# Graph 1's gates and scores in parts of 384 and 128 nodes instead of two halves

## The chip, the cores and the metric

The kernel runs on the 8 cores of one Trainium2 chip. Each core works on two graphs of its own and nothing passes between cores. The metric is the device time of the slowest core, in microseconds (us).

A core has these engines: TensorE (PE in the profile; its weight loads are listed apart as PEld), VectorE (DVE), ScalarE (ACT), GpSimd (POOL) and SyncE (SP, which issues transfers). They run on their own and wait for one another by semaphores. TensorE writes into PSUM, which has eight banks of 512 float columns on 128 partitions.

## The reference

For each graph (512 nodes, 128 features) there are two layers with a residual sum and a layer norm after each. Cut to what matters here:

```python
# layer 0: convolution over nodes, message passing, GRU gate
gi = concat(x_conv, x_nmp) @ w_ih.T + b_ih          # 256 -> 3 x 128
gh = x @ w_hh.T + b_hh                              # 128 -> 3 x 128
r = sigmoid(gi_r + gh_r)
z = sigmoid(gi_z + gh_z)
n = tanh(gi_n + r * gh_n)
x = layernorm(x + (1 - z) * n + z * x)
# layer 1: graph attention over all pairs of nodes
zz = x @ W.T + bW
e = leaky_relu(ai[:, None] + aj[None, :])           # ai, aj: one number per node, from zz
att = softmax(where(adj > 0, e, -9e15) with a sink)
x = layernorm(x + att @ zz)
```

The gates work on nodes one by one. The scores e need aj of every node at once: row i of e holds ai of node i and aj of all 512 nodes.

## The kernel before

Feature-major layout in layer 0: a [128 x 512] tile holds 128 features on partitions and the graph's 512 nodes as columns. Every matrix product of the gates is made of products of a rounded ("high") and a rest ("low") half in the type fp32r: `three` issues three products for the hidden part, `by_high` and `by_low` three more for each input. From the transposition of y on, the layout turns to node-major: four chunks of 128 nodes.

Each engine runs one list of steps written out by hand at the end of its block, so the order of work on an engine is the order of those calls, and the waits in each function are semaphores. There is no scheduler.

Graph 0 is worked on in one part. Graph 1 is the last of the two, and from its gates on it is worked on in two parts listed in `PARTS`: before, nodes 0 to 255 (k = 1) and 256 to 511 (k = 2). For each part k the steps are:

- On TensorE `rz_hidden`, `rz_messages` and `conv_rz` sum up the gates r and z in PSUM (six products each), then `n_sum` and `conv_n` sum up n (three products each). The order is: `rz_hidden(2)`, `rz_messages(2)`, `rz_hidden(1)`, `rz_messages(1)`, `conv_rz(1)`, `conv_rz(2)`, `n_sum(1)`, `conv_n(1)`, `n_sum(2)`, `conv_n(2)`. `rz_hidden(1)` writes bank `B_R`, which held the convolution, and so waits until DVE has read it (`conv_sum_done`). `conv_rz` waits for the convolution's two halves `xc` (ACT) and `xc_low` (DVE).
- ACT takes `r_gate` and `z_gate` (L550, L559) out of PSUM, DVE makes q1, `x_part` (L871) and q2, ACT `n_gate` (L567), DVE two products and the sum `y` (L882).
- TensorE transposes y (`y_turn`, L1323) and multiplies it by W (`z_product`, L1336). DVE takes the norm's moments (L888, L896), POOL the power -1/2 of the variance (`norm_scale`, L367: one column per chunk of 128 nodes), and DVE then makes `z_att` (L916) and z (L1022).
- TensorE spreads aj of the part over all partitions by transposing a broadcast column. `aj_ahead` (L1345) does so for part 1 into a bank of its own, `aj_everywhere` (L1358) for both parts into the bank that all four score rows read. ACT makes the leaky scores: for rows 0 and 1 the columns of part 1 early (`leaky_ahead`, L640) and those of part 2 afterwards (`leaky_rest`, L646), and rows 2 and 3 whole (L633).

Around these steps stands work of graph 0: between the gates and `y_turn(1)` TensorE transposes graph 0's attention (`p_turn(0, ...)`, L1380, 16 transpositions), and between `aj_ahead` and the first `p_turn(1, ...)` it multiplies graph 0's attention by z (L1393). After that, for each of graph 1's score rows, DVE masks (L1045), ACT takes the exponential (L582), TensorE transposes, DVE or ACT copies out of PSUM, TensorE multiplies; then come the norm, the output and the store.

Of the kernel before, what the change touches and what calls it, by code (L numbers as in the profile page):

```python
# [21 lines left out]
ACT = mybir.ActivationFunctionType  # L22
# [4 lines left out]
def resnorm_kernel(nc, xT_dram, adj_dram, adjT_dram, w_dram, cols_dram, rows_dram, out_dram, TAPS, SE):  # L27
    G, D, N = xT_dram.shape
    P = 128
    C = N // P  # L30
    EVEN, ODD = TAPS // 2 + 1, TAPS // 2
    PAD = TAPS // 2
    HALF = N // 2
# [7 lines left out]
    MASKED = -9e15  # L41


    PARTS = [(g, 0, N) for g in range(G - 1)] + [(G - 1, 0, HALF), (G - 1, HALF, N)]

    parts_to = [sum(p[0] <= g for p in PARTS) for g in range(G)]

    parts_of = [[k for k, p in enumerate(PARTS) if p[0] == g] for g in range(G)]

    def nodes(k):  # L50
        return slice(PARTS[k][1], PARTS[k][2])

    def chunks(k):
        return range(PARTS[k][1] // P, PARTS[k][2] // P)

    ctx = ExitStack()
    with ctx:
# [3 lines left out]
        def sem(name):  # L61
# [12 lines left out]
        leaked, scores = (raw[:, k * C * WITH_SINK:(k + 1) * C * WITH_SINK].rearrange("p (c n) -> p c n", c=C)  # L74
                          for k in range(2))
# [14 lines left out]
        FAR, HH = 2 * NEAR, EVEN + ODD  # L90
        TAP_SUM = HH + 3
        IH_CONV, IH_MSG = 0, 3
# [36 lines left out]
        xc_low, xn_low = sb("xc_low", [P, N], F32R), sb("xn_low", [P, N], F32R)  # L129
# [11 lines left out]
        AJ, AI = 0, 1  # L141
        z_att = sb("z_att", [P, C, 2])
# [9 lines left out]
        B_R, B_Z, B_IN, B_HN, B_A, B_B, B_C, B_D = [  # L152
            ctx.enter_context(nc.psum_tensor(f"bank{k}", [P, N], F32)) for k in range(8)]
        B_CONV = B_R


        RZ = [(B_R[:], B_Z[:])] * (G - 1) + [(B_R[:, 0:HALF], B_R[:, HALF:N]), (B_Z[:, 0:HALF], B_Z[:, HALF:N])]
        N_BANK = [B_IN] * (G - 1) + [B_A, B_B]
        HN_BANK = [B_HN] * (G - 1) + [B_B]
        CONV1_BANK = [B_B] * (G - 1) + [B_C]  # L160
        MSG_BANK = [(B_A, B_D)] * (G - 1) + [(B_D, B_C)]
        Y_BANK = [B_C] * (G - 1) + [B_R, B_Z]
        Z_BANK = [(B_D, B_D, B_Z, B_Z)] * (G - 1) + [(B_A, B_A, B_B, B_B)]
        AJ_BANK = [B_IN] * G
        P_BANK = [(B_C, B_D, B_IN, B_Z)] * (G - 1) + [(B_C, B_A, B_R, B_C)]
        LAST_HALF = B_A
        AJ_AHEAD = B_D

        def out_chunk(g, c):

            if g < G - 1:
                return B_HN[:, c * D:(c + 1) * D]
            bank, at = ((B_B, D + 2), (B_D, D), (B_IN, 3 * D), (B_Z, 3 * D))[c]
            return bank[:, at:at + D]

        def chunk(ap, c, width=P):
            return ap[:, c * width:(c + 1) * width]
# [2 lines left out]
            return b[:, 0:2 * AUG].rearrange("p (c f) -> p c f", c=2)  # L180

        def z_chunk(g, c):
            return chunk(Z_BANK[g][c], c % 2, D + 2)


        SPLITS = (("sums", TAP_SUM, TAP_SUM + ODD), ("near", 0, FAR), ("far", FAR, HH),
# [13 lines left out]
        def raw_of(name):  # L200
# [29 lines left out]
        s = {n: sem(n) for n in (  # L230

            "h_even_done xh_done0 xh_done1 xl_done0 xl_done1 x_shifted_done conv1_mm h1_done h_diff_done hho_done hlo_done hhd_done "
            "hld_done msg_mm msg_raw_done msg_done uv_sh uv_sl uv_squares uv_sum1 uv_sum "
            "uv_sqh uv_sql uv_squares_done uv_terms_done uv_mm U_done V_done dist_mm E_done AT_done0 AT_done1 AT_done2 AT_done3 "
            "shared_mm x_shared_done conv2_mm conv_sum_done xc_done xc_low_done nmp_mm xn_done xn_low_done "
            "hn_mm rz_mm n_mm "

            "ghb_done tr_done tz_done q1_done q2_done nn_done x_part_done n_part_done y_done "
# [44 lines left out]
        def _(pool):  # L283
# [78 lines left out]
            def norm_scale(k):  # L362

                g, cs = PARTS[k][0], slice(chunks(k)[0], chunks(k)[-1] + 1)
                pool.wait_ge(s["mv_done"], k + 1)
# [95 lines left out]
        def _(act):  # L461
# [82 lines left out]
            def r_gate(k):  # L544
                g, at = PARTS[k][0], nodes(k)
                act.wait_ge(s["rz_mm"], k + 1)
                act.wait_ge(gru_ready, 1)
                if g:
                    act.wait_ge(s["q1_done"], parts_to[g - 1])
                act.activation(tr[:, at], RZ[k][0], ACT.Tanh, bias=gru_half[:, 0:1], scale=0.5).then_inc(s["tr_done"], 1)  # L550

# [84 lines left out]
            def leaky_ahead(c):  # L636

                act.wait_ge(s["aj_ahead_mm"], 1)
                act.wait_ge(s["z_att_done"], parts_of[G - 1][0] + 1)
                act.activation(leaked[:, c, 0:HALF], AJ_AHEAD[:, 0:HALF], ACT.Prelu, bias=z_att[:, c, AI:AI + 1],  # L640
                               scale=1.0, alpha=ALPHA)

            def leaky_rest(c):

                act.wait_ge(s["aj_mm"], parts_to[G - 1])
                act.activation(leaked[:, c, HALF:N], AJ_BANK[G - 1][:, HALF:N], ACT.Prelu, bias=z_att[:, c, AI:AI + 1],  # L646
                               scale=1.0, alpha=ALPHA).then_inc(s["leaky_done"], 1)

            def seed_from_y(c):
# [93 lines left out]
        def _(dve):  # L743
# [176 lines left out]
            def seed(c):  # L920

                g = G - 1
                k = parts_of[g][c // 2]
                dve.wait_ge(s["den_folded"], c + 1)
                if c == 0:
                    dve.wait_ge(s["z_mm"], len(PARTS))
                if c == 1:
                    dve.wait_ge(s["leaky_done"], C * g + 2)
                if c == 2:
                    dve.wait_ge(s["leaky_done"], C * (g + 1))  # L930
                dve.wait_ge(s["mv_done"], k + 1)
                dve.tensor_scalar(out_chunk(g, c), chunk(Y_BANK[k], c), mv[:, c, 0:1], scale_den[:, c:c + 1],
                                  ALU.subtract, ALU.mult).then_inc(s["x1_seeded1"], 1)
# [240 lines left out]
        def _(pe):  # L1174
            def three(out, w, r, start, stop):

                pe.matmul(out, w[0], r[0], start=start, stop=False)  # L1177
                pe.matmul(out, w[0], r[1], start=False, stop=False)  # L1178
                return pe.matmul(out, w[1], r[0], start=False, stop=stop)  # L1179
# [6 lines left out]
            def by_low(out, k, low, stop):  # L1186
                return pe.matmul(out, gate_wh[:, k, :], low, start=False, stop=stop)  # L1187

            def weight(k):
                return wh[:, k, :], wl[:, k, :]  # L1190

            def x_parts(g):
                return xh[:, g, :], xl[:, g, :]
# [71 lines left out]
            def rz_hidden(k, gates):  # L1265

                g, at = PARTS[k][0], nodes(k)
                pe.wait_ge(split["hh"], 1)
                pe.wait_ge(s[f"xl_done{g}"], 1)
                for a in gates:  # L1270
                    if RZ[k][a].tensor.name == B_R.name:
                        pe.wait_ge(s["conv_sum_done"], g + 1)
                    else:
                        pe.wait_ge(s["x_shared_done"], g + 1)
                        if g:
                            pe.wait_ge(s["z_done0"], 1)
                    three(RZ[k][a], weight(HH + a), [p[:, at] for p in x_parts(g)], a == 0 or g < G - 1, False)

            def rz_messages(k, gates):

# [3 lines left out]
                for a in gates:  # L1284
                    by_high(RZ[k][a], IH_MSG + a, xn[:, at], False)
                pe.wait_ge(s["xn_low_done"], g + 1)
# [5 lines left out]
            def conv_rz(k):  # L1292

                g, at = PARTS[k][0], nodes(k)
                pe.wait_ge(gates_split, 1)
                pe.wait_ge(s["xc_done"], g + 1)
                for a in (0, 1):
                    by_high(RZ[k][a], IH_CONV + a, xc[:, at], False)
                pe.wait_ge(s["xc_low_done"], g + 1)
                for a in (0, 1):  # L1300
                    last = by_low(RZ[k][a], IH_CONV + a, xc_low[:, at], g == G - 1 and a > 0)
                if g == G - 1:
                    last.then_inc(s["rz_mm"], 1)

# [56 lines left out]
            def p_turn(g, c):  # L1361

                i = C * g + c
                pe.wait_ge(s["p_done"], i + 1)
                if g and c == 2:
                    pe.wait_ge(s["x1_seeded1"], 2)
                if g and c == 3:
                    pe.wait_ge(s["pT_done0"], g + 1)
                pe.wait_ge(s[f"z_done{g}"], len(parts_of[g]))
                if not g and c in (0, 3):  # L1370
                    pe.wait_ge(s["x1_seeded0"], C)
                if not g and c == 3:
                    pe.wait_ge(s["tz_done"], len(PARTS))
                if g and c == 0:
                    pe.wait_ge(s["pT_done0"], g)
                for m in range(C):
                    if (g, c, m) == (G - 1, C - 1, C // 2):
                        pe.wait_ge(s["pT_done1"], g + 1)
                    bank = LAST_HALF if (g, c) == (G - 1, C - 1) and m >= C // 2 else P_BANK[g][c]
                    last = pe.transpose(chunk(bank, m), scores[:, c, m * P:(m + 1) * P], ident[:])  # L1380
                last.then_inc(s["pT_mm"], 1)
# [239 lines left out]
```

## Time and profile before

| | |
|---|---|
| median of 3 runs | 76.38 us (76.21 to 76.64) |
| the profiled execution's own time | 76.44 us |
| its span, first to last instruction, slowest core | 74.6 us |
| spans of the 8 cores | 74.1 to 74.6 us |
| PE busy | 67.2 us, 90% of the span |
| PEld busy | 54.5 us, 73% |
| DVE busy | 54.3 us, 73% |
| ACT busy | 42.8 us, 57% |
| POOL busy | 24.7 us, 33% |

The profiled execution took 76.44 us by the same clock as the runs, 0.06 us above their median; 1.84 us of it lie outside the span. Busy times of different engines overlap. A matmul's row gives its start and how long it took from end to end; consecutive matmuls overlap in the array, so what one costs in a full stream is the distance between starts, not the length in the row.

### The profile page before, as it was taken

Reading aid. Unit: us, or ns where it says so; the run is one execution under the profiler, and the core shown is the slowest. Engines: PE = TensorE matmul, PEld = TensorE weight load, DVE = VectorE, ACT = ScalarE, POOL = GpSimd, SP = SyncE. Lnnn points to the kernel's source line nnn. Section 1 sums busy time; section 2 is a strip of 40 time slices with the busy share of each in tenths; the row PEclk is TensorE's granted clock in tenths of the full one; section 3 lists DMA queues with packets and bytes.
Section 4 is the critical chain, followed back from the end, with each engine's and each line's share of the span. In section 5 each row is a group of like instructions: output and inputs, shape, how many; then the busy total and the mean of one; then the engine's idle time right before and its main releaser. Section 6 shows DMA issues by size and latency. Waiting matters only on the chain.

```text
span 74.6 us, 1429 instructions; the slowest of 8 cores (74.1 to 74.6 us)
## 1 busy us (share of the span) xinstructions
PE 67.2 (90%) x424; PEld 54.5 (73%) x424; DVE 54.3 (73%) x154; ACT 42.8 (57%) x84; POOL 24.7 (33%) x61
## 2 busy tenths in 40 slices
PE   3999997999999999999999999999999999999000
PEld 1336675689994586889999944999999897899000
DVE  5203849969999999969988679344299869998900
ACT  0635574299490094579333084989569299943600
POOL 5164981009999456000003300010000701119600
PEclk9999999999999999999999999999999999999985
DMA  1888989999999300000000000000000000000081
GB/s 15 238 166 256 250 221 354 337 263 352 331 338 308 132 4 0 0 0 0 4 0 9 0 4 0 0 0 0 0 9 0 0 0 4 0 0 0 0 246 35
DMA packets 4633, 7.24 MB, mean 97 GB/s; under 512 B 401, under 2 KB 1810, under 8 KB 4626
## 3 DMA queue, kind: packets, MB, share of 16 engines
q1 hardware_dynamic: 3952, 6.88, 30.9%
q10 hardware_dynamic: 674, 0.27, 1.4%
q8 instruction: 3, 0.05, 0.2%
q14 instruction: 4, 0.03, 0.1%
HBM read 6.63 MB, written 0.52 MB: 96 GB/s over the span
## 4 chain that ended last, share of the span: by engine, by line
PE 76%; DMA 10%; DVE 5%; SPq 2%; issue 1%; DVEq 0%
DMA attention_space<-weights_dram 10%; PE bank L1393 10%; PE bank L1311 9%; PE bank L1177 9%; PE bank L1178 8%; PE bank L1179 8%; PE bank L1380 4%; PE bank L1183 4%; PE bank L1187 4%; PE bank L1184 4%; PE bank L1460 3%; PE bank L1225 2%; PE bank L1336 2%; DVE attention_space L1054 2%; PE bank L1213 1%; DVE out_sb L1006 1%
## 5 line engine op out<-in xcount | busy, mean ns | idle before, releaser
L1177 PE MATMUL bank<-hh,wh 128*128 128x256 f32 x41 | 12.1, 295 | 0.0
L1178 PE MATMUL bank<-hl,wh 128*128 128x256 f32 x41 | 11.6, 282 | 0.0
L1179 PE MATMUL bank<-hh,wl 128*128 128x256 f32 x41 | 11.6, 282 | 0.0
L367 POOL TENSOR_TENSOR rstd<-mv,half_power 128x2 f32<-128x2 f32 (+1 forms) x3 | 2.8, 927 | 18.6 <-DVE mv L896 18.6
L1393 PE MATMUL bank<-z,attention_space 128*128 128x128 f32 x64 | 8.3, 278 | 0.1
L1178 PEld LDWEIGHTS bank<-hl,wh 128*128 128x128 f32 x41 | 7.7, 189 | 0.5 <-issue 0.2
L1177 PEld LDWEIGHTS bank<-hh,wh 128*128 128x128 f32 x41 | 7.8, 189 | 0.3 <-issue 0.2
L1393 PEld LDWEIGHTS bank<-z,attention_space 128*128 128x128 f32 x64 | 7.6, 192 | 0.5 <-DVE attention_space L1002 0.3
L1179 PEld LDWEIGHTS bank<-hh,wl 128*128 128x128 f32 x41 | 7.7, 188 | 0.0
L960 DVE TENSOR_TENSOR AT<-E,adjT 128x512 f32<-128x512 f32 x8 | 7.6, 955 | 0.2 <-ACT E L519 0.2
L1311 PE MATMUL bank<-AT,msg 128*128 128x512 f32 x16 | 7.2, 592 | 0.0
L1054 DVE TENSOR_TENSOR attention_space<-attention_space 128x256 f32<-128x256 f32 x4 | 2.6, 658 | 5.8 <-DMA attention_space<-weights_dram 5.8
L519 ACT ACTIVATE E<-bank 128x512 f32<-128x512 f32 x8 | 4.6, 590 | 2.9 <-PE bank L1225 1.9
L1045 DVE CUSTOM_DVE_ANT_0 attention_space<-attention_space,adj_in 128x512 f32<-128x512 f32 x8 | 5.1, 688 | 1.1 <-ACT attention_space L646 0.6
L582 ACT ACTIVATE attention_space<-attention_space,neg_max 128x513 f32<-128x513 f32 x8 | 5.7, 722 | 0.1
L371 POOL TENSOR_TENSOR wl<-attention_space,wh 128x1024 fp32r<-128x1024 f32 (+1 forms) x2 | 3.9, 1929 | 5.1 <-ACT wh L471 5.1
L633 ACT ACTIVATE attention_space<-bank,z_att 128x512 f32<-128x512 f32 x6 | 3.8, 689 | 2.8 <-PE bank L1358 2.8
L1405 PE MATMUL bank<-blank 128*128 128x512 bf16 x12 | 4.3, 513 | 1.2 <-DVE blank L745 1.2
L1311 PEld LDWEIGHTS bank<-AT,msg 128*128 128x128 f32 x16 | 2.9, 190 | 2.9 <-issue 2.9
L471 ACT ACTIVATE wh<-attention_space 128x1024 fp32r<-128x1024 f32 (+2 forms) x4 | 3.8, 946 | 1.6 <-DMA attention_space<-weights_dram 1.6
L1380 PE MATMUL bank<-ident,attention_space 128*128 128x128 f32 x32 | 4.4, 277 | 0.0
L1460 PE MATMUL bank<-h,attention_space 128*128 128x256 f32 x16 | 4.1, 394 | 0.5 <-DVE attention_space L1054 0.5
(158 smaller groups left out, 168.3 us busy)
## 6 DMA issues: line engine op xcount, KB each, us to landing
adjT<-adjT_dram SPq DMA_DIRECT2D x2, 1024.0 KB, 13.9
adj_in<-adj_dram SPq DMA_DIRECT2D x2, 1024.0 KB, 15.0
attention_space<-weights_dram SPq DMA_DIRECT2D x1, 576.0 KB, 7.8
xT<-xT_dram SPq DMA_DIRECT2D x2, 256.0 KB, 6.1
attention_space<-weights_dram SPq DMA_DIRECT2D x2, 256.0 KB, 5.7
gate_w<-weights_dram SPq DMA_DIRECT2D x1, 384.0 KB, 10.8
out_dram<-out_sb ACTq DMA_DIRECT2D x1, 256.0 KB, 2.6
out_dram<-out_sb SPq DMA_DIRECT2D x2, 128.0 KB, 3.4
```

What stands on the lines that cost most here:

```text
L519: act.activation(E[:, c % 2, :], (B_A, B_B)[c % 2][:], ACT.Exp).then_inc(s["E_done"], 1)
L582: act.activation(scores[:, c, :], leaked[:, c, :], ACT.Exp, bias=neg_max[:, c:c + 1], scale=-1.0, accum_out=den[:, g, c:c + 1]).then_inc(s ...
L960: dve.tensor_tensor(AT[:, c, :], E[:, c % 2, :], adjT[:, g, c, :], ALU.mult).then_inc(s[f"AT_done{c}"], 1)
L1045: dve.tensor_tensor_reduce(out=leaked[:, c, 0:N], in0=leaked[:, c, 0:N], in1=no_edge[:, g, c, :], scale=-1.0, scalar=-SINK, op0=ALU.add, o ...
L1177: pe.matmul(out, w[0], r[0], start=start, stop=False)
L1178: pe.matmul(out, w[0], r[1], start=False, stop=False)
L1179: return pe.matmul(out, w[1], r[0], start=False, stop=stop)
L1311: last = pe.matmul(B_A[:], msg[:, c, :], AT[:, c, :], start=c == 0, stop=c == C - 1)
L1380: last = pe.transpose(chunk(bank, m), scores[:, c, m * P:(m + 1) * P], ident[:])
L1393: last = pe.matmul(out_chunk(g, c), pT[:, c, m * P:(m + 1) * P], z[:, g, m, :], start=False, stop=m == C - 1, skip_group_check=True)
L1405: pe.matmul(bank[:], blank[:, 0:P], blank[:], start=True, stop=True)
L1460: last = pe.matmul(B_Z[:, 0:HALF], raw_sums[:, a, :], odd_h(a), start=a == 0, stop=a == ODD - 1)
```

## The change

`PARTS` now cuts graph 1 at node 384: part 1 has three chunks of 128 nodes, part 2 has one. All steps of a part take their widths from there. r and z of part 1 no longer fit into one bank (2 x 384 columns), so they get `B_R` and `B_Z`; r and z of part 2 move to `B_IN`, with a wait for graph 0's leaky scores that were read from that bank. The other lines move tiles to banks that are free then (three z chunks in `B_A`, the output chunks, the banks of the score rows' transpositions 2 and 3), and change the waits of `p_turn` and `seed` accordingly. The order of calls on every engine is unchanged.

```diff
-    PARTS = [(g, 0, N) for g in range(G - 1)] + [(G - 1, 0, HALF), (G - 1, HALF, N)]
+    LONG = N - P
+    PARTS = [(g, 0, N) for g in range(G - 1)] + [(G - 1, 0, LONG), (G - 1, LONG, N)]
...
-        RZ = [(B_R[:], B_Z[:])] * (G - 1) + [(B_R[:, 0:HALF], B_R[:, HALF:N]), (B_Z[:, 0:HALF], B_Z[:, HALF:N])]
+        RZ = [(B_R[:], B_Z[:])] * (G - 1) + [(B_R[:, 0:LONG], B_Z[:, 0:LONG]), (B_IN[:, 0:P], B_IN[:, P:2 * P])]
...
-        Z_BANK = [(B_D, B_D, B_Z, B_Z)] * (G - 1) + [(B_A, B_A, B_B, B_B)]
+        Z_BANK = [(B_D, B_D, B_Z, B_Z)] * (G - 1) + [(B_A, B_A, B_A, B_B)]
...
-        P_BANK = [(B_C, B_D, B_IN, B_Z)] * (G - 1) + [(B_C, B_A, B_R, B_C)]
+        P_BANK = [(B_C, B_D, B_IN, B_Z)] * (G - 1) + [(B_C, B_A, B_C, B_R)]
...
-                act.activation(leaked[:, c, 0:HALF], AJ_AHEAD[:, 0:HALF], ACT.Prelu, bias=z_att[:, c, AI:AI + 1],
+                act.activation(leaked[:, c, 0:LONG], AJ_AHEAD[:, 0:LONG], ACT.Prelu, bias=z_att[:, c, AI:AI + 1],
...
-                act.activation(leaked[:, c, HALF:N], AJ_BANK[G - 1][:, HALF:N], ACT.Prelu, bias=z_att[:, c, AI:AI + 1],
+                act.activation(leaked[:, c, LONG:N], AJ_BANK[G - 1][:, LONG:N], ACT.Prelu, bias=z_att[:, c, AI:AI + 1],
...
                 if c == 1:
-                    dve.wait_ge(s["leaky_done"], C * g + 2)
+                    dve.wait_ge(s["leaky_done"], C * g + 3)
...
                     if RZ[k][a].tensor.name == B_R.name:
                         pe.wait_ge(s["conv_sum_done"], g + 1)
+                    elif RZ[k][a].tensor.name == B_IN.name:
+                        pe.wait_ge(s["leaky_done"], C * g)
                     else:
...
                 if g and c == 2:
-                    pe.wait_ge(s["x1_seeded1"], 2)
-                if g and c == 3:
                     pe.wait_ge(s["pT_done0"], g + 1)
+                if g and c == 3:
+                    pe.wait_ge(s["x1_seeded1"], 3)
...
-                if not g and c == 3:
-                    pe.wait_ge(s["tz_done"], len(PARTS))
+                if not g and c in (2, 3):
+                    pe.wait_ge(s["tz_done"], len(PARTS) + 2 - c)
```

The first place is TensorE's list at the gates of graph 1, from `rz_messages(2)` to the first products of `rz_hidden(1)` (xn is the message input, xh and xl the two halves of x; bank0 is `B_R`, bank1 `B_Z`, bank2 `B_IN`). Before:

```order
L1183 MATMUL bank1<-xn,gate_wh 128x256
L1184 MATMUL bank1<-xn,gate_wl 128x256
L1183 MATMUL bank1<-xn,gate_wh 128x256
L1184 MATMUL bank1<-xn,gate_wl 128x256
L1187 MATMUL bank1<-xn_low,gate_wh 128x256 x2
L1177 MATMUL bank0<-xh,wh 128x256
L1178 MATMUL bank0<-xl,wh 128x256
L1179 MATMUL bank0<-xh,wl 128x256
```

And of the changed kernel, at the same place:

```order
L1184 MATMUL bank2<-xn,gate_wh 128x128
L1185 MATMUL bank2<-xn,gate_wl 128x128
L1184 MATMUL bank2<-xn,gate_wh 128x128
L1185 MATMUL bank2<-xn,gate_wl 128x128
L1188 MATMUL bank2<-xn_low,gate_wh 128x128 x2
L1178 MATMUL bank0<-xh,wh 128x384
L1179 MATMUL bank0<-xl,wh 128x384
L1180 MATMUL bank0<-xh,wl 128x384
```

No instruction moved and none was added: 24 products of 256 columns became products of 128, and 24 became products of 384.

The second place is TensorE's list from graph 0's transpositions to graph 1's first ones (y, z_att and the attention products). Before:

```order
L1380 MATMUL bank<-ident,attention_space 128x128 x16
L1323 MATMUL bank<-ident,y 128x128 x2
L1336 MATMUL bank<-z_w,y 128x130 x2
L1323 MATMUL bank<-ident,y 128x128 x2
L1336 MATMUL bank<-z_w,y 128x130 x2
L1393 MATMUL bank<-z,attention_space 128x128 x4
L1345 MATMUL bank<-ident,z_att 128x128 x2
L1358 MATMUL bank<-ident,z_att 128x128 x2
L1393 MATMUL bank<-z,attention_space 128x128 x2
L1358 MATMUL bank<-ident,z_att 128x128 x2
L1393 MATMUL bank<-z,attention_space 128x128 x10
```

And of the changed kernel:

```order
L1383 MATMUL bank<-ident,attention_space 128x128 x16
L1326 MATMUL bank<-ident,y 128x128 x3
L1339 MATMUL bank<-z_w,y 128x130 x3
L1326 MATMUL bank<-ident,y 128x128
L1339 MATMUL bank<-z_w,y 128x130
L1396 MATMUL bank<-z,attention_space 128x128 x4
L1348 MATMUL bank<-ident,z_att 128x128 x3
L1361 MATMUL bank<-ident,z_att 128x128 x3
L1396 MATMUL bank<-z,attention_space 128x128 x2
L1361 MATMUL bank<-ident,z_att 128x128
L1396 MATMUL bank<-z,attention_space 128x128 x10
```

One transposition and one product of y moved from part 2 to part 1, one `aj_everywhere` with them, and `aj_ahead` has one transposition more.

The third place is DVE's list from the first gate step to the second sum y (q is q1 or q2, nn is n and its product). Before:

```order
L847 SCALAR_TENSOR_TENSOR q<-tr,ghb 128x256
L871 SCALAR_TENSOR_TENSOR x_part<-tz,xT 128x256
L847 SCALAR_TENSOR_TENSOR q<-tr,ghb 128x256
L856 TENSOR_TENSOR q<-q,bank 128x256
L871 SCALAR_TENSOR_TENSOR x_part<-tz,xT 128x256
L856 TENSOR_TENSOR q<-q,bank 128x256
L862 SCALAR_TENSOR_TENSOR nn<-tz,nn 128x256
L882 TENSOR_TENSOR y<-x_part,nn 128x256
```

And of the changed kernel:

```order
L848 SCALAR_TENSOR_TENSOR q<-tr,ghb 128x384
L872 SCALAR_TENSOR_TENSOR x_part<-tz,xT 128x384
L848 SCALAR_TENSOR_TENSOR q<-tr,ghb 128x128
L857 TENSOR_TENSOR q<-q,bank 128x384
L872 SCALAR_TENSOR_TENSOR x_part<-tz,xT 128x128
L857 TENSOR_TENSOR q<-q,bank 128x128
L863 SCALAR_TENSOR_TENSOR nn<-tz,nn 128x384
L883 TENSOR_TENSOR y<-x_part,nn 128x384
```

The list is the same; the steps of part 1 are half as wide again, those of part 2 half as wide.

## Rows read from the trace of the kernel before

**Rows 1.** The page's chain that ended last: shares of the span by engine

```profile
PE 76%; DMA 10%; DVE 5%; SPq 2%; issue 1%; DVEq 0%
```

**Rows 2.** Busy time by engine (instructions) and granted clock, 46.6 to 62.7 us

```profile
46.60:62.70 16.10, 16.08 (x139) 15.74 (x137) 10.43 (x35) 12.95 (x32) 1.72 (x4) 1.00 0.00 1
```

**Rows 3.** Instructions of PE in order: start us, length us, line, tiles, shape

```profile
49.32 0.28 PE L1177 MATMUL bank<-xh,wh 128*128 128x256 f32 x1
...
52.17 0.28 PE L1183 MATMUL bank<-xc,gate_wh 128*128 128x256 f32 x1
...
55.02 1.91 PE L1380 MATMUL bank<-ident,attention_space 128*128 128x128 f32 x16
56.77 0.38 PE L1323 MATMUL bank<-ident,y 128*128 128x128 f32 x2
...
59.19 0.43 PE L1345 MATMUL bank<-ident,z_att 128*128 128x128 f32 x2
...
62.71 1.35 PE L1380 MATMUL bank<-ident,attention_space 128*128 128x128 f32 x8
```

**Rows 4.** PE in order, first and last of ten fp32r products of 512 columns

```profile
26.46 0.39 PE L1178 MATMUL bank<-xl,wh 128*128 128x512 f32 x1
...
28.57 0.40 PE L1184 MATMUL bank<-xc,gate_wl 128*128 128x512 f32 x1
```

**Rows 5.** Weight loads (PEld) in order, around products of two columns (L1202, L1203)

```profile
25.89 0.30 PEld L1203 LDWEIGHTS bank<-cols 128*128 128x128 f32 x2
26.12 0.19 PEld L1177 LDWEIGHTS bank<-xh,wh 128*128 128x128 f32 x1
26.23 0.19 PEld L1178 LDWEIGHTS bank<-xl,wh 128*128 128x128 f32 x1
```

**Rows 6.** Instructions of ACT in order, with the idle time before and its releaser

```profile
43.21 2.42 ACT L633 ACTIVATE attention_space<-bank,z_att 128x512 f32<-128x512 f32 x4 [2.76 <-PE bank L1358]
...
53.08 0.47 ACT L550 ACTIVATE tr<-bank,gru_half 128x256 f32<-128x256 f32 x1 [0.78 <-PE bank L1187]
...
55.11 0.51 ACT L567 ACTIVATE nn<-q,cols 128x256 f32<-128x256 f32 x1 [0.46 <-DVE q L856]
...
59.66 0.84 ACT L640 ACTIVATE attention_space<-bank,z_att 128x256 f32<-128x256 f32 x2 [1.43 <-PE bank L1345]
...
61.27 0.69 ACT L633 ACTIVATE attention_space<-bank,z_att 128x512 f32<-128x512 f32 x1
61.84 0.73 ACT L582 ACTIVATE attention_space<-attention_space,neg_max 128x513 f32<-128x513 f32 x1
```

**Rows 7.** Instructions of DVE in order

```profile
34.88 0.68 DVE L871 SCALAR_TENSOR_TENSOR x_part<-tz,xT 128x512 f32<-128x512 f32 x1
...
49.52 0.75 DVE L834 SCALAR_TENSOR_TENSOR conv_sum<-bank,bn_scale,x_shared 128x512 f32<-128x512 f32 x1 [1.55 <-PE bank L1179]
...
53.95 0.43 DVE L871 SCALAR_TENSOR_TENSOR x_part<-tz,xT 128x256 f32<-128x256 f32 x1
...
54.66 0.41 DVE L856 TENSOR_TENSOR q<-q,bank 128x256 f32<-128x256 f32 x1
...
56.12 0.43 DVE L882 TENSOR_TENSOR y<-x_part,nn 128x256 f32<-128x256 f32 x1
...
57.25 0.49 DVE L888 BATCH_NORM_STATS2 stats<-bank 128x6 f32<-128x128 f32 x2
...
58.79 0.35 DVE L916 SCALAR_TENSOR_TENSOR z_att<-bank,rstd,att_const 128x2 f32<-128x2 f32 x2 [0.19 <-POOL rstd L367]
...
61.05 0.69 DVE L1045 CUSTOM_DVE_ANT_0 attention_space<-attention_space,adj_in 128x512 f32<-128x512 f32 x1 [0.63 <-ACT attention_space L646]
```

**Rows 8.** Groups of POOL by line and shape: busy us, mean ns of one

```profile
L367 POOL TENSOR_TENSOR rstd<-mv,half_power 128x4 f32<-128x4 f32 x1 | 1.4, 1386 | 11.1 <-DVE mv L896 11.1
L367 POOL TENSOR_TENSOR rstd<-mv,half_power 128x2 f32<-128x2 f32 x2 | 1.4, 698 | 7.6 <-DVE mv L896 7.6
...
L427 POOL TENSOR_TENSOR rstd<-mv,half_power 128x4 f32<-128x4 f32 x1 | 1.0, 1041 | 0.0
```

More of the change, by code:

```diff
@@ L172, in out_chunk @@
                 return B_HN[:, c * D:(c + 1) * D]
-            bank, at = ((B_B, D + 2), (B_D, D), (B_IN, 3 * D), (B_Z, 3 * D))[c]
+            bank, at = ((B_B, 0), (B_D, 2 * D), (B_IN, 3 * D), (B_Z, 3 * D))[c]
             return bank[:, at:at + D]
@@ L182, in z_chunk @@
         def z_chunk(g, c):
-            return chunk(Z_BANK[g][c], c % 2, D + 2)
+            return chunk(Z_BANK[g][c], c % 2 if g < G - 1 else c % 3, D + 2)
         SPLITS = (("sums", TAP_SUM, TAP_SUM + ODD), ("near", 0, FAR), ("far", FAR, HH),
@@ L922, in seed @@
                 g = G - 1
-                k = parts_of[g][c // 2]
+                k = parts_of[g][c * P >= LONG]
                 dve.wait_ge(s["den_folded"], c + 1)
@@ L1276, in rz_hidden @@
                             pe.wait_ge(s["z_done0"], 1)
-                    three(RZ[k][a], weight(HH + a), [p[:, at] for p in x_parts(g)], a == 0 or g < G - 1, False)
+                    three(RZ[k][a], weight(HH + a), [p[:, at] for p in x_parts(g)], a == 0 or k < len(PARTS) - 1, False)
             def rz_messages(k, gates):
@@ L1300, in conv_rz @@
                 for a in (0, 1):
-                    last = by_low(RZ[k][a], IH_CONV + a, xc_low[:, at], g == G - 1 and a > 0)
+                    last = by_low(RZ[k][a], IH_CONV + a, xc_low[:, at], k == 1 or k == 2 and a > 0)
                 if g == G - 1:
@@ L1365, in p_turn @@
                 if g and c == 2:
-                    pe.wait_ge(s["x1_seeded1"], 2)
+                    pe.wait_ge(s["pT_done0"], g + 1)
                 if g and c == 3:
-                    pe.wait_ge(s["pT_done0"], g + 1)
+                    pe.wait_ge(s["x1_seeded1"], 3)
                 pe.wait_ge(s[f"z_done{g}"], len(parts_of[g]))
```

## The prediction, made before the changed kernel ran

> **What bounds the kernel now.** I read the page's chain first: three quarters of the span end on TensorE [rows 1]. Then the stretch that the change touches, from graph 1's odd taps to its first score transposition: TensorE is busy 16.08 of 16.10 us there, DVE 10.43 and ACT 12.95, at a granted clock of 1.00, which is the 2.4 GHz level [rows 2]. So before 62.71 us every microsecond added to TensorE is added to the end, and DVE and ACT have slack that covers a delay only until TensorE runs out of other work. Where it would run out is read from the three lists in order of time [rows 3, 6, 7]: `y_turn(1)` starts at 56.77, when y of part 1 has been ready since 56.55 (56.12 + 0.43), so 0.2 us of cover there; `aj_ahead` starts at 59.19, 0.05 after z_att's two rows end (58.79 + 0.35), so no cover at all; and `p_turn(1, 0)` at 62.71 straight behind graph 0's attention products. Two of these three places hang on part 1, which the change makes half as long again.
>
> **The change, part by part.** No step is added or moved; sizes change. Shifts are against the times of before.
>
> Price of a product. Graph 1's gates issue 48 fp32r products of 256 columns; the 24 from 49.32 to 52.17 start 0.119 apart (2.85 / 24) [rows 3]. Nine of 512 columns take 28.57 - 26.46 = 2.11, 0.234 each [rows 4]. Midway, one of 384 columns costs 0.177. No row has an fp32r product of 128 columns. From below: half of 256 columns, 0.06. From above: a plain float product, which issues as two instructions (L1203 is one product and two loads [rows 5]) of 128 columns at 0.109 each (sixteen one-instruction transpositions from 55.02 to 56.77 [rows 3]), 0.22. Between them lies the nearest row: weight loads behind products of only two columns start 0.11 apart, the fp32r loads of L1177 and L1178 among them (26.12, 26.23) [rows 5], where the products themselves have next to nothing to stream. Every short product has a load of its own, so I take 0.11 and keep 0.06 and 0.22 for the range.
>
> (a) The gates. 24 x (0.11 + 0.177 - 2 x 0.119) = +1.18 on TensorE: the pair of widths costs 0.287 where two halves cost 0.238. The order tells when each part is done. The 12 short products of part 2 end at 49.32 + 1.32 = 50.64; conv_sum is read by 50.27 (49.52 + 0.75) [rows 7], so `rz_hidden(1)` still doesn't wait, but only by 0.3. The 18 long ones to the end of `conv_rz(1)` take 3.18 and end at 53.82, against 52.88 (52.17 + 6 x 0.119): +0.94. The gates end at 56.20, against 55.02: +1.18. The new wait for graph 0's leaky scores costs nothing: those ended at 45.63 (43.21 + 2.42) [rows 6].
>
> (b) y of part 1. DVE's same step takes 0.43 at 256 columns and 0.68 at 512 [rows 7]: +0.13 for 384, -0.12 for 128. ACT's leaky scores take about 0.47 at 256 (two in 0.84, overlapping) and 0.69 at 512 [rows 6]: +0.11 and -0.11. r comes +0.94, its tanh +0.11, then q1 and x of part 1 and q1 of part 2 stand ahead of q2: +0.13 +0.13 -0.12, so q2(1) starts at +1.19 = 55.85. (By TensorE, conv_n(1) ends at 53.82 + 6 x 0.11 + 6 x 0.177 = 55.54, so DVE sets it.) Then q2 +0.13, n's tanh +0.11, n's product +0.13, y itself +0.13: y(1) is ready +1.69, at 58.24. TensorE has done the gates and the 16 transpositions of graph 0 at 56.20 + 1.75 = 57.95, so the cover is used up and it idles 0.3. `y_turn(1)` starts at 58.29, +1.52.
>
> (c) z_att of part 1. Three transpositions instead of two, +0.11, and 0.25 from their end to DVE (as from `aj_ahead`, 59.19 + 0.22, to ACT at 59.66): the moments start at 58.87, against 57.25 where DVE's own y(2) held them, +1.62. From there to z_att took 1.54. A third chunk adds 0.2 for its statistics and 0.1 for its aggregate; POOL's power takes 0.70 for two columns and 1.04 to 1.39 for four [rows 8], and I take 0.95 for three, +0.25 (0 to +0.69 by those rows). z_att starts +2.17 and lasts 0.09 longer: `aj_ahead` at 61.45, +2.26. What waits behind it on TensorE: both `aj_everywhere` and twelve of the sixteen block products of graph 0's attention, all behind the late z_att in program order, so that they can't cover it.
>
> (d) The scores. `aj_ahead` has a third transposition, +0.11; `leaky_ahead` twice +0.11 and `leaky_rest` twice -0.11 on the same ACT queue cancel. So the exponential of row 0 (61.84) moves +2.4, and on TensorE the work from `aj_ahead` to `p_turn(1, 0)` (3.52) grows by one transposition, 0.11 (3 + 3 + 1 instead of 2 + 2 + 2): 65.08, +2.4. Both meet there as they did before.
>
> (e) From `p_turn(1, 0)` on nothing has another size. Of the bank moves, `p_turn(1, 2)` waits for a copy that precedes its old release on DVE, `p_turn(1, 3)` for the third seed, which stands on DVE ahead of the copy that TensorE needs before it anyway; z of three chunks sits in one bank, and their readers are DVE in order. I take 0 for all of these; the cover is DVE's order, and if it failed a seed is a step of about 0.4.
>
> The Trainium skill, page "TensorE: Matmul & The Clock Gate", section "Back-to-back issue gap", states that an isolated warm product costs N / 2.4 + 2.5 ns, 56 ns for 128 columns, and about 81 ns in a stream with weight loads. By the first, 24 short products would be 1.3 us cheaper than in (a), by the second 0.7. Its first rule would give 109 ns for 256 columns and 216 for 512, and this trace has 119 and 234, so the measurement decides and the rule is a rival below.
>
> Sum: +2.3 (2.26 to `aj_ahead`, 0.11 behind it, rounded down since both ends of the POOL price are open), on the profiled execution's 76.44, which is 0.06 above the median: **78.7**. Without the DVE, ACT and POOL terms the sum would be TensorE's +1.18 alone, 77.6.
>
> **The rivals.**
>
> *Short products at half price (0.06).* For it: 256 against 512 columns scale with the width [rows 3, 4]. Against it: loads 0.11 apart [rows 5]. The gates would then cost TensorE nothing, but the short ones end at 50.04 and TensorE waits for conv_sum until 50.31; `conv_rz(1)` ends at 53.49, +0.61 instead of +0.94, and (b) to (d) stand: +2.0, 78.4. Half the price saves only 0.3, since part 1's own chain is what is late.
>
> *Short products at the price of plain float (0.22).* For it: the type is untried below 256 columns in this trace; against it: no row shows such a price for fp32r. Gates +3.82; `conv_rz(1)` at 55.14 and conv_n(1) at 57.52, so TensorE sets q2(1), and y(1) comes under the cover again; `y_turn(1)` +3.8, plus (c) and (d) 0.8: +4.6, 81.0.
>
> *Not slower: part 2 is what ends last.* The score rows need aj of all nodes, and the last piece, `leaky_rest`, becomes 128 wide: two steps on ACT 0.11 shorter each, so 76.2, no change or a little faster. It decides if z_att(1) is no later than 59.14, that is if all of (a) to (c) is absorbed. For it: DVE is idle for 5.7 and ACT for 3.15 us in the stretch [rows 2]. Against it: the idle time lies ahead of part 1's r, not behind it, and `aj_ahead` follows z_att by 0.05.
>
> *TensorE's cost alone.* y(1) and z_att(1) come in time and only +1.18 counts: 77.6. Against it the cover of 0.2 and 0.05 above.
>
> **How the numbers follow.** Short products near 0.11 with the chain of (b) to (d): 0.52, 78.7 (78.1 to 79.2 with POOL's price at its ends). Half price: 0.12, 78.4. Plain-float price, or between 0.13 and 0.22: 0.22, 79.2 to 81.0. TensorE alone: 0.06. Not slower: 0.08. For 8 in 10 the range runs from 77.4, which takes in TensorE's cost alone, to 81.1; the likeliest one's own is 78.1 to 79.2. No change within 0.5% (0.4 us, about what runs of this kernel can tell) 0.04, faster 0.04, slower 0.92.
>
> **What would show it.** Right: short gate products start 0.10 to 0.13 apart and long ones 0.17 to 0.18; the gates end about 56.2; TensorE idles some 0.3 ahead of `y_turn(1)` and 0.7 to 1.0 ahead of `aj_ahead`; POOL's first power of graph 1 takes 0.85 to 1.05; from `p_turn(1, 0)` on the lists look the same, 2.3 later. Wrong: short products 0.06 or 0.2 apart, `aj_ahead` without idle time before it, or a new wait behind `p_turn(1, 0)`.

## The result and the profile after

| | before | changed |
|---|---|---|
| median | 76.41 us (4 runs, 76.21 to 76.64) | 78.63 us (4 runs, 78.22 to 78.80) |
| ratio | 1 | 1.0279, 95% interval 1.0236 to 1.0322 |
| span, slowest core | 74.6 us | 76.8 us |
| PE busy | 67.2 us | 69.4 us |
| DVE, ACT, POOL busy | 54.3, 42.8, 24.7 us | 53.8, 42.8, 24.8 us |

Slower by 2.1 us (2.79% of 76.41); in a later set the changed kernel came out at 1.0259 (1.0230 to 1.0287). The forecast was +2.3 and 78.7. Five executions that were slower than the others of their kernel (one of run 1, two each of runs 2 and 4; 79.70 to 85.41 us) are in none of the ratios.

The profiled execution of the changed kernel reaches the gates 0.40 later than that of before (49.72 against 49.32 in [rows 3]), ahead of anything that was changed; the first weights landed 0.9 later in that execution (11.28 against 10.37). So I compare distances from the first gate product on. To `p_turn(1, 0)` it was 13.39 (62.71 - 49.32), and now it is 15.39: **+2.00**. From there to the end of the last output step on DVE it is 8.16 before and 8.17 after.

The page's shares of the chain that ended last, by engine, answer to [rows 1]:

```profile
PE 42%; issue 25%; DMA 11%; DVE 7%; POOL 3%; ACT 3%; SPq 2%; DVEq 0%; POOLq 0%; ACTq 0%
```

And the pieces of that chain, in order of time (start us, length us, what), between the gates and the scores:

```profile
50.90 9.24 issue
...
60.17 0.86 POOL rstd L368
...
61.06 0.07 DVE z_att L917
...
61.59 0.55 PE bank L1348 x3
...
62.65 0.43 ACT attention_space L641
```

Before, the chain ran along TensorE from the odd taps to `p_turn(1, 0)`. Now it goes through part 1's power on POOL, z_att on DVE, `aj_ahead` and the leaky scores. The view loses the track ahead of the power: what it calls "issue" (9.24, and 7.62 ahead of it) is POOL standing idle, and what ended that idle time was the moments on DVE (mv, in POOL's row below). So neither the gates nor y are in this chain, and its shares can't be set against those of before; the lists in order of time have to do it. Line numbers of the changed kernel are one to three higher.

TensorE in order of time, answering to [rows 3]:

```profile
49.72 0.22 PE L1178 MATMUL bank<-xh,wh 128*128 128x128 f32 x1
49.77 0.28 PE L1179 MATMUL bank<-xl,wh 128*128 128x128 f32 x1
49.89 0.28 PE L1180 MATMUL bank<-xh,wl 128*128 128x128 f32 x1
...
51.00 0.39 PE L1178 MATMUL bank<-xh,wh 128*128 128x384 f32 x1
51.23 0.34 PE L1179 MATMUL bank<-xl,wh 128*128 128x384 f32 x1
...
54.18 0.22 PE L1184 MATMUL bank<-xc,gate_wh 128*128 128x128 f32 x1
...
56.51 1.93 PE L1383 MATMUL bank<-ident,attention_space 128*128 128x128 f32 x16
58.58 0.55 PE L1326 MATMUL bank<-ident,y 128*128 128x128 f32 x3
...
59.97 1.05 PE L1396 MATMUL bank<-z,attention_space 128*128 128x128 f32 x8
61.59 0.54 PE L1348 MATMUL bank<-ident,z_att 128*128 128x128 f32 x3 [0.56 <-DVE z_att L917]
...
65.11 1.36 PE L1383 MATMUL bank<-ident,attention_space 128*128 128x128 f32 x8
```

The 2.00 can be counted here. The gates take 6.79 (49.72 to 56.51) instead of 5.70: +1.09. The 16 transpositions behind them take 1.75 as before and are done at 58.26; `y_turn(1)` starts at 58.58, so TensorE stands idle for 0.32, where it had no pause. From `y_turn(1)` to the attention products it is 1.39, before 1.35. Those take 0.89, so they are through at 60.86, and `aj_ahead` starts at 61.59, 0.73 later, where before the pause was 0.18 (58.12 + 0.89 to 59.19). 1.09 + 0.32 + 0.04 + 0.55 = 2.00. From `aj_ahead` to `p_turn(1, 0)` it is 3.52 in both.

The stretch as a whole (it begins 0.40 later, at 47.00, and ends with `p_turn(1, 0)`), answering to [rows 2], and ACT, DVE and POOL, answering to [rows 6 to 8]:

```profile
47.00:65.10 18.10, 17.40 (x140) 16.93 (x138) 10.43 (x35) 12.78 (x32) 1.73 (x4) 1.00 0.00 1
```

```profile
54.38 0.58 ACT L551 ACTIVATE tr<-bank,gru_half 128x384 f32<-128x384 f32 x1 [1.68 <-PE bank L1188]
...
62.16 1.05 ACT L641 ACTIVATE attention_space<-bank,z_att 128x384 f32<-128x384 f32 x2 [2.59 <-PE bank L1348]
63.11 0.63 ACT L647 ACTIVATE attention_space<-bank,z_att 128x128 f32<-128x128 f32 x2
63.61 0.71 ACT L634 ACTIVATE attention_space<-bank,z_att 128x512 f32<-128x512 f32 x1
64.24 0.73 ACT L583 ACTIVATE attention_space<-attention_space,neg_max 128x513 f32<-128x513 f32 x1
```

```profile
56.15 0.55 DVE L857 TENSOR_TENSOR q<-q,bank 128x384 f32<-128x384 f32 x1
...
57.97 0.56 DVE L883 TENSOR_TENSOR y<-x_part,nn 128x384 f32<-128x384 f32 x1
...
59.17 0.69 DVE L889 BATCH_NORM_STATS2 stats<-bank 128x6 f32<-128x128 f32 x3
59.78 0.32 DVE L897 BATCH_NORM_AGGREGATE mv<-stats 128x2 f32<-128x9 f32 x3
...
61.06 0.47 DVE L917 SCALAR_TENSOR_TENSOR z_att<-bank,rstd,att_const 128x2 f32<-128x2 f32 x3 [0.56 <-POOL rstd L368]
```

```profile
L368 POOL TENSOR_TENSOR rstd<-mv,half_power 128x3 f32<-128x3 f32 x1 | 0.9, 852 | 9.3 <-DVE mv L897 9.3
```

TensorE's clock is at the 2.4 GHz level throughout this stretch (1.00), so the idle time cost no clock. DVE now waits 0.56 for POOL's power, where it waited 0.19 [rows 7].

### The profile page after: what moved, and what is told of

It is laid out like the page before. It is cut to its first block, busy times and chain, and to the rows that moved or that the text cites. A ratio compares the mean times of both kernels' runs of the same rounds, so it can differ in the third digit from the quotient of the medians.

```text
span 76.8 us, 1430 instructions; the slowest of 8 cores (76.2 to 76.8 us)
## 1 busy us (share of the span) xinstructions
PE 69.4 (90%) x425; PEld 56.4 (73%) x425; DVE 53.8 (70%) x154; ACT 42.8 (56%) x84; POOL 24.8 (32%) x61
## 4 chain that ended last, share of the span: by engine, by line
PE 42%; issue 25%; DMA 11%; DVE 7%; POOL 3%; ACT 3%; SPq 2%; DVEq 0%; POOLq 0%; ACTq 0%
DMA attention_space<-weights_dram 11%; PE bank L1396 5%; PE bank L1178 5%; PE bank L1179 5%; PE bank L1180 5%; PE bank L1314 4%; POOL rstd L368 3%; PE bank L1463 3%; PE bank L1226 2%; PE bank L1184 2%; PE bank L1188 2%; PE bank L1185 2%; DVE attention_space L1055 1%; DVE z_att L917 1%; DVE out_sb L1007 1%
## 5 line engine op out<-in xcount | busy, mean ns | idle before, releaser
L368 POOL TENSOR_TENSOR rstd<-mv,half_power 128x4 f32<-128x4 f32 (+2 forms) x3 | 2.8, 928 | 19.7 <-DVE mv L897 19.7
```

Of the source, the lines that this page charges most:

```text
L368: pool.tensor_tensor(rstd[:, cs], mv[:, cs, 1], half_power[:, cs], ALU.pow).then_inc(s["rstd_done"], 1)
```

## The experiments

Each was timed beside runs of the kernel before on its chip (76.46 to 76.56 us in the median); a difference in us is the ratio's excess times that median. The last column is the distance from the first gate product to `p_turn(1, 0)` in the kernel's own trace, which was 13.39 before and 15.39 in the changed kernel.

| run | ratio to before, 95% interval | us against before | distance |
|---|---|---|---|
| 1 whole gates, parts 384 and 128 | 1.0240 (1.0199 to 1.0280) | +1.84 | 15.15 |
| 2 whole gates, halves | 1.0085 (1.0057 to 1.0112) | +0.65 | 14.05 |
| 3 halves, power twice | 1.0064 (1.0039 to 1.0088) | +0.49 | 14.06 |
| 4 halves, products split | 1.0194 (1.0139 to 1.0249) | +1.49 | 14.57 |
| 5 changed, two products moved into the pause | 1.0244 (1.0218 to 1.0271) | +1.87 | 15.39 |
| 6 changed, no power of part 1 | 1.0189 (1.0161 to 1.0218) | +1.45 | 14.85 |
| 7 halves, no power of part 1 | 0.9976 (0.9956 to 0.9996) | -0.18 | 13.22 |
| 8 changed, short products of 64 features | 1.0253 (1.0231 to 1.0275) | +1.93 | 15.23 |
| 9 changed, beside run 8 | 1.0259 (1.0230 to 1.0287) | +1.98 | 15.39 |

Theory: part 1 is half as long again on DVE, ACT and POOL, its y and z_att come after TensorE's cover has run out, and this sets the end together with the price of the short products. Rivals: TensorE's price alone; the bank moves and waits.

**Runs 1 and 2: the same TensorE work, two widths.** The gates of graph 1 are summed up for all 512 nodes at once; the parts begin behind them.

```diff
-            rz_hidden(2, (0, 1))
...
-            conv_n(2)
+            whole_gates()
...
+                for a, bank in ((1, B_Z), (0, B_R)):
...
+                    three(bank[:], weight(HH + a), x_parts(g), True, False)
...
+                    by_high(bank[:], IH_MSG + a, xn[:], False)
...
+                    by_low(bank[:], IH_MSG + a, xn_low[:], False)
...
+                last.then_inc(s["rz_mm"], 2)
...
+                by_low(B_A[:], IH_CONV + 2, xc_low[:], True).then_inc(s["n_mm"], 2)
```

> The changed kernel with r, z and n of graph 1 summed up for all 512 nodes at once on TensorE (24 products of 512 columns, z ahead of r); ACT, DVE and all that follows keep the parts of 384 and 128. No short product is left: TensorE's gates cost 24 x 0.234 = 5.6, 0.1 less than in the kernel before, but r of part 1 comes at about 53.5 + 0.2 (+0.7 against before). Theory 'part 1's chain': +1.6 to +1.8 against before (78.0 to 78.2), with idle time of about 0.9 or more ahead of y_turn(1) and of aj_ahead. Rival 'TensorE's price alone': the short products were all of it, so about the time before, 76.3. Rival 'bank moves': unchanged from the changed kernel, +2.2.

> The kernel before (halves) with the same whole-graph gates on TensorE as in the run with parts of 384 and 128: TensorE's gates are equal in both, so the difference of the two is the width of the parts on ACT, DVE and POOL alone. Theory 'part 1's chain': +0.5 to +0.7 against before (r is later by 0.7), and 1.0 to 1.2 below the run with 384 and 128. Rival 'TensorE's price alone': 76.3, and no difference between the two.

TensorE's rows of run 1, and below of run 2:

```profile
55.85 1.94 PE L1414 MATMUL bank<-ident,attention_space 128*128 128x128 f32 x16 [0.35 <-ACT tz L560]
58.34 0.55 PE L1357 MATMUL bank<-ident,y 128*128 128x128 f32 x3 [0.55 <-DVE y L883]
...
61.34 0.54 PE L1379 MATMUL bank<-ident,z_att 128*128 128x128 f32 x3 [0.56 <-DVE z_att L917]
...
64.87 1.36 PE L1414 MATMUL bank<-ident,attention_space 128*128 128x128 f32 x8
```

```profile
57.82 0.44 PE L1354 MATMUL bank<-ident,y 128*128 128x128 f32 x2
...
60.41 0.43 PE L1376 MATMUL bank<-ident,z_att 128*128 128x128 f32 x2
...
63.94 1.36 PE L1411 MATMUL bank<-ident,attention_space 128*128 128x128 f32 x8
```

With no short product left, the parts of 384 and 128 are still 1.84 us slower than before (1.76 in the trace), where +1.6 to +1.8 was expected; TensorE only waits more (0.35 for z's gate, which this order brings late in both runs, 0.55 for y, 0.56 for z_att). By starts the last two pauses are 0.74 and 0.72, where I had expected about 0.9 or more. With the same gates, halves cost +0.65. The 1.1 to 1.2 between the two runs (15.15 - 14.05 in the traces) is the width of part 1 behind the gates. TensorE's price alone is refuted as the cause. The bank moves lie in run 1 as in the changed kernel, except those of the gates; every pause in its rows names y, z or z_att as what it waited for, none a bank.

**Run 3: one link of the chain longer, in halves.**

```diff
+                if k == 1:
+                    pool.tensor_tensor(spare[:, cs], mv[:, cs, 1], half_power[:, cs], ALU.pow)
                 pool.tensor_tensor(rstd[:, cs], mv[:, cs, 1], half_power[:, cs], ALU.pow).then_inc(s["rstd_done"], 1)
```

> The kernel before with POOL's power of part 1 taken twice (once into a spare column, 0.70), and nothing else. TensorE's work is the same. Theory 'part 1's chain', by which z_att(1) has no cover: +0.6 to +0.7 against before (77.0), all of it as idle time ahead of aj_ahead. Rival 'TensorE's price alone': DVE and POOL have time to spare there, no change (below 0.1).

```profile
59.86 0.43 PE L1348 MATMUL bank<-ident,z_att 128*128 128x128 f32 x2 [0.69 <-DVE z_att L919]
...
63.38 1.37 PE L1383 MATMUL bank<-ident,attention_space 128*128 128x128 f32 x8
```

0.67 in the trace, all of it ahead of `aj_ahead` (59.86 against 59.19 with the gates at the same 49.32); 0.49 (0.30 to 0.67) in the times, where +0.6 to +0.7 was expected. So in the kernel before, 0.70 us on an engine that is busy for a third of the span moves TensorE's list by 0.67.

**Run 4: TensorE's price without the longer chain.** In halves, twelve products of part 2 as two of 128 columns each.

```diff
-            conv_rz(2)
+            conv_rz_split(2)
             n_sum(1)
             conv_n(1)
-            n_sum(2)
-            conv_n(2)
+            n_split(2)
...
+                    for into, at in quarters(k):
+                        by_high(RZ[k][a][:, into], IH_CONV + a, xc[:, at], False)
```

> The kernel before with twelve of the gates' products of part 2 (conv_rz, n_sum, conv_n; 256 columns) issued as two of 128 columns each: 12 x (2 x 0.111 - 0.119) = +1.24 of TensorE time ahead of graph 0's transpositions, no other engine's work touched. If short products cost 0.111 with every width of output and TensorE's time there counts one for one: +1.2 against before (77.6), no idle time of TensorE added. If short products cost half of 256 columns: no change. Theory 'part 1's chain' allows the first, since TensorE's time is on the path as well.

```profile
53.78 0.22 PE L1183 MATMUL bank<-xc,gate_wh 128*128 128x128 f32 x1
53.84 0.28 PE L1184 MATMUL bank<-xc,gate_wl 128*128 128x128 f32 x1
53.95 0.27 PE L1183 MATMUL bank<-xc,gate_wh 128*128 128x128 f32 x1
...
57.11 1.94 PE L1413 MATMUL bank<-ident,attention_space 128*128 128x128 f32 x16
```

The short products stand 0.11 apart here too, except behind a longer one (0.06 to 0.07). The gates take 6.90 (from 50.21), +1.20, and the distance grows by 1.18: one for one, for time added ahead of graph 0's transpositions. The times say 1.06 to 1.91.

**Run 5: two of TensorE's products moved into the pause ahead of `aj_ahead`.**

```diff
+            attention(0, 1, 0, 2)
             aj_ahead()
             aj_everywhere(1)
-            attention(0, 1, 0, 2)
```

> The changed kernel with two block products of graph 0's attention (0.45 of TensorE) moved from behind aj_everywhere(1) to ahead of aj_ahead, where TensorE idled 0.56. TensorE's queue is shorter by 0.45 behind aj_ahead. Theory 'part 1's chain': ACT's leaky scores and exponentials behind aj_ahead set the end together with TensorE, so the time stays within 0.1 of the changed kernel (78.5 to 78.7). Rival 'TensorE's work sets the end from aj_ahead on': 0.45 below the changed kernel.

Its weight loads (PEld) show where the 0.45 went:

```profile
62.70 0.13 PEld L1361 LDWEIGHTS bank<-ident,z_att 128*128 128x128 f32 x1 [0.27 <-DVE z_att L917]
...
65.32 0.42 PEld L1383 LDWEIGHTS bank<-ident,attention_space 128*128 128x128 f32 x4 [0.26 <-ACT attention_space L583]
```

The distance is 15.39, to the hundredth that of the changed kernel. So from `aj_ahead` on ACT sets the time, and TensorE waits for it. The saved time turned into a wait for part 2's z_att (0.27) and one for the exponential of row 0 (0.26). The interval of the times alone doesn't separate the two theories here (1.0244 against 1.0259 and 1.0279 of the changed kernel); the trace does.

**Runs 6 and 7: the power taken away, in both kernels.** Part 1's -1/2 power becomes a product.

```diff
-                pool.tensor_tensor(rstd[:, cs], mv[:, cs, 1], half_power[:, cs], ALU.pow).then_inc(s["rstd_done"], 1)
+                power = ALU.mult if k == 1 else ALU.pow
+                pool.tensor_tensor(rstd[:, cs], mv[:, cs, 1], half_power[:, cs], power).then_inc(s["rstd_done"], 1)
```

> The changed kernel without the power -1/2 of part 1: POOL multiplies instead (about 0.2 instead of 0.85), so the norm of part 1 is left out and its output differs from the reference. Theory 'part 1's chain': aj_ahead starts as soon as TensorE is through with attention (0, 0), the idle time of 0.56 ahead of it goes and the time falls by 0.5 to 0.6 (78.1). Rival 'TensorE's price alone': no change.

> The kernel before without the power -1/2 of part 1 (POOL multiplies instead; the norm of part 1 is left out). Theory 'part 1's chain': in halves TensorE idles only about 0.17 ahead of aj_ahead, so 0.1 to 0.2 below before (76.2 to 76.3), although the chain of part 1 is shorter by 0.5 as in the run with 384 and 128. If the power were on the path in full: 0.5 below before.

POOL and then TensorE, of run 6:

```profile
59.94 0.19 POOL L369 TENSOR_TENSOR rstd<-mv,half_power 128x3 f32<-128x3 f32 x1 [9.27 <-DVE mv L898]
```

```profile
59.75 1.05 PE L1397 MATMUL bank<-z,attention_space 128*128 128x128 f32 x8
60.82 0.54 PE L1349 MATMUL bank<-ident,z_att 128*128 128x128 f32 x3
...
64.34 1.36 PE L1384 MATMUL bank<-ident,attention_space 128*128 128x128 f32 x8
```

The chain is 0.66 shorter (0.85 to 0.19), and the distance falls by 0.54: the pause ahead of `aj_ahead` goes from 0.73 to 0.18. In halves the same edit takes 0.17 off the distance and 0.18 off the time (0.03 to 0.34): there TensorE's own work stands right behind.

**Runs 8 and 9: the short products at half the price.**

```diff
+            def some(k, out):
+                return out[0:P // 2] if k == 2 else out
...
-                    by_high(RZ[k][a], IH_MSG + a, xn[:, at], False)
+                    by_high(some(k, RZ[k][a]), IH_MSG + a, xn[:, at], False)
...
+                m = out.shape[0]
+                pe.matmul(out, gate_wh[:, k, 0:m], high, start=start, stop=False)
```

> The changed kernel with the 24 short products of part 2 made for 64 of the 128 output features only (weights of 64 columns; the other half of part 2's gates is left out, so its output differs from the reference). What streams, 128 columns of nodes, stays; the weight load is halved. If the load is what sets 0.111 apart, the short products stand about 0.06 apart and TensorE's gates cost some 1.2 less; if the streaming sets it, they stay at 0.111. Given 0.06, theory 'part 1's chain': rz_hidden(1) then has to wait about 0.3 for conv_sum, part 1's r is only 0.3 earlier, and the time falls by 0.3 against the changed kernel, with 0.9 instead of 0.3 of idle time ahead of y_turn(1). Rival 'TensorE's price alone': 1.2 below the changed kernel.

> The changed kernel itself, on the same chip as the run with half the features, to have both against the same runs of before: 1.024 to 1.032 times before, as in its first runs.

TensorE of run 8:

```profile
50.43 0.22 PE L1179 MATMUL bank<-xh,wh 128*64 128x128 f32 x1
50.49 0.22 PE L1180 MATMUL bank<-xl,wh 128*64 128x128 f32 x1
...
51.53 0.41 PE L1179 MATMUL bank<-xh,wh 128*128 128x384 f32 x1 [0.22 <-DVE conv_sum L835]
...
56.54 1.94 PE L1388 MATMUL bank<-ident,attention_space 128*128 128x128 f32 x16
59.13 0.55 PE L1331 MATMUL bank<-ident,y 128*128 128x128 f32 x3 [0.65 <-DVE y L883]
...
65.66 1.04 PE L1388 MATMUL bank<-ident,attention_space 128*128 128x128 f32 x5
```

The same 128 columns now stand 0.06 apart: the weight load set 0.11. (In the changed kernel the short product that comes first behind a longer one shows the same with full weights: 49.72 to 49.77.) TensorE's gates take 6.11 instead of 6.79, with a wait for conv_sum in them as expected. But the distance falls by 0.16 only, and the time by 0.05 (the intervals overlap). I had expected 0.3; `rz_hidden(1)` starts 1.10 after the first gate product, where I had reckoned 1.0, against 1.28 in the changed kernel. conv_sum's row ends 0.95 after that product, and TensorE starts another 0.15 later; I had allowed 0.04. By TensorE's price alone the distance would have fallen by as much as the gates, 0.68. What was saved is idle time ahead of `y_turn(1)`: 0.84 (58.29 to 59.13) instead of 0.32.

**Where the 2.00 lies.** Part 1's chain can be read in three pieces: from the first gate product to r on ACT, from r to `aj_ahead`, and from there to `p_turn(1, 0)`. r's rows of runs 1, 2 and 8 are

```profile
54.14 0.58 ACT L551 ACTIVATE tr<-bank,gru_half 128x384 f32<-128x384 f32 x1 [1.44 <-PE bank L1188]
```

```profile
54.31 0.47 ACT L550 ACTIVATE tr<-bank,gru_half 128x256 f32<-128x256 f32 x1 [1.44 <-PE bank L1187]
```

```profile
54.93 0.58 ACT L551 ACTIVATE tr<-bank,gru_half 128x384 f32<-128x384 f32 x1 [1.51 <-PE bank L1190]
```

| | to r | r to `aj_ahead` | `aj_ahead` to `p_turn(1, 0)` |
|---|---|---|---|
| before | 3.76 | 6.11 | 3.52 |
| changed | 4.66 | 7.21 | 3.52 |
| run 1, parts 384 and 128 | 4.42 | 7.20 | 3.53 |
| run 2, halves | 4.42 | 6.10 | 3.53 |
| run 8, parts 384 and 128 | 4.50 | 7.20 | 3.53 |

The middle piece depends on the width of part 1 alone, whatever TensorE's products cost: 1.10 of the 2.00. The other 0.90 is r, which comes late because the 18 products of part 1 ahead of it are longer (3.18 instead of 2.13); the twelve short ones ahead of those are cheaper than before by 0.15. So, other than the theory had it, the price of the short products hardly counts in the changed kernel: at half of it the distance was 0.16 shorter, as conv_sum then held TensorE up.

No version with all of the computation beats the kernel before, and run 7 bounds what a faster power of part 1 could win there at 0.34 us.

## Why the prediction was right, and where its sizes were off

*What bounds the kernel.* Run 3 bears out that z_att(1) had no cover, run 4 that TensorE's time counts one for one ahead of graph 0's transpositions. That this holds for all of TensorE's time before 62.71 was too strong. A busy time of 16.08 in 16.10 hid two waits, which the weight loads of the kernel before show:

```profile
59.19 0.19 PEld L1345 LDWEIGHTS bank<-ident,z_att 128*128 128x128 f32 x2 [0.21 <-DVE z_att L916]
...
62.71 0.42 PEld L1380 LDWEIGHTS bank<-ident,attention_space 128*128 128x128 f32 x4 [0.16 <-ACT attention_space L582]
```

TensorE already waited for z_att ahead of `aj_ahead` (hence the 0.17 of run 7), and `p_turn(1, 0)` stood behind the exponential of row 0, not straight behind graph 0's products.

*(a) The gates.* Right in mechanism: short products 0.11 apart and set by their loads (run 8), long ones 0.174 (51.23 to 54.18 is 17 of them). The size was 1.09, forecast 1.18. The 24 short ones took 2.52 rather than 2.64, since the three that stand first behind a longer one cost only 0.05 to 0.06; the 24 long ones took 4.27, as forecast (4.25), since the two that stand first behind short ones cost 0.22 to 0.23. r of part 1 came at 54.38, +0.90 from the gates' start, forecast +0.94.

*(b) y of part 1.* y is ready at 58.53, +1.58, forecast +1.69: 0.04 of the difference came with r, 0.06 with the steps ahead of q2 (+1.09, forecast +1.19). The idle time ahead of `y_turn(1)` is 0.32, forecast 0.3.

*(c) z_att of part 1.* This step was mis-sized. I took +0.55 from the statistics to z_att for the third chunk; it took 0.35 (59.17 to 61.06 is 1.89, before 1.54): 0.20 for the statistics as forecast, but 0.15 instead of 0.25 for the power (0.85) and nothing instead of 0.1 for the aggregate (0.39 from its start to the power's in both). With the 0.10 that the moments came earlier than forecast (+1.52 for +1.62), and z_att 0.04 longer, `aj_ahead` came +2.00, forecast +2.26.

*(d) The scores.* Forecast +0.11 behind `aj_ahead`, measured nothing. TensorE's third transposition is there, but it falls into the 0.16 that TensorE waited for ACT before. And on ACT it is 2.65 from `aj_ahead` to the exponential of row 0 in both kernels: the scores begin 0.10 later behind `aj_ahead`, the leaky scores ahead of row 2's cost more for the long ones (0.95 from the first L641 to the first L647, before 0.88), but the two short ones only 0.50, where two of 256 columns took 0.73, and row 2's own 0.63 instead of 0.57. The sum of the terms, 2.3, was thus too large by 0.3 in this stretch. (The lower end of the likeliest case, 78.1, doesn't follow from POOL's price alone: without its 0.25 the sum is 78.5.) The times, 1.80 to 2.46 by their interval, can't tell 2.0 from 2.3, and that the median lies within 0.1 of the forecast is partly luck.

*(e) The bank moves.* Right: 8.16 and 8.17 behind `p_turn(1, 0)`, and behind it the weight loads wait for the same two things as before: the exponential of row 1 (0.29, before 0.28) and the copy on DVE (0.33, before 0.32). No row shows a wait for a bank.

*The rivals.* Half price: run 8 made it true, and most of the loss stayed, as the rival said (it gave 78.4 against 78.7); the saving was 0.16 rather than 0.3. Plain-float price: 0.11 is far from 0.22. Not slower: refuted by the result. TensorE alone: refuted by runs 1 and 2.

The Trainium skill, page "TensorE: Matmul & The Clock Gate", section "LDWEIGHTS (loading the stationary operand)", states that a load takes its number of columns divided by 1.2, in ns: 107 for 128 and 53 for 64. The trace agrees for these fp32r weights at 128 columns (products 0.111 apart) and comes near it at 64 (0.060). The same page of the Trainium skill, section "Back-to-back issue gap", gives 56 ns for an isolated product of 128 columns. That is met here only where no full load stands between two starts: by the short products that come first behind a longer one (0.05 and 0.06), and by those of run 8 with half the weights (0.060).

## What to carry to other kernels

Here cutting work into unequal parts lengthened the chain of the part that comes first, on TensorE ahead of r and on the other engines behind it, and that cost more than TensorE's total. Before making a part longer, look up where its results are waited for without cover: a pause of 0.05 to 0.2 us in front of the consumer says that every further 0.1 us on that chain is about 0.1 us of the kernel, however idle its engines look (run 3: 0.67 for 0.70). The other way it holds only as far as the pause goes (run 7: 0.17 for 0.50 taken off the chain). And a shorter product is cheaper only until its weight load takes longer than its columns.

## What the runs showed that I had not expected

- From the first gate product on, traces of different executions agree to 0.01 us: the distance is 15.39 in both of the changed kernel and in the one of run 5.
- The -1/2 power on POOL has its own price per column: 0.55, 0.70 and 0.85 us for one, two and three, but for four columns 1.39 at L367 and 1.04 at L427 of the kernel before [rows 8]. Why the two differ stays open.
- A long product behind short ones starts the next one late: 51.00 to 51.23 is 0.23, where long ones stand 0.174 apart. The first short product gains about 0.06 and the first long one gives it back.
